# Paged attention: a different order of the steps of a round, and loads and splits moved across stage boundaries

## The edit

In the attention, the steps within a round are put in another order. TensorE's transposes and values move from i-2 and i-3 to i-3 and i-4, ScalarE's copies of them by one round as well. VectorE makes the key remainder ahead of normalising, and queries are split ahead of the waits for the keys and the scores, with a semaphore of their own for the load; the mask is made at the end of the sequence's second round. Across the boundaries: the lengths, the first sequence's queries and its new keys are loaded in `cached_qkv`; the first half of the output stage's first split is done in four pieces; the last product is computed in three passes of float32r, with the weights and `y3` split by ScalarE and VectorE during the last head group.

```diff
@@ PageTables / cached_qkv
+    def load_new(self, sp, b, queries, keys, q_done, done, qk):
+        mine = qk[bass.ds(b, 1), :, :].rearrange("o d n -> (o d) n")
+        sp.dma_start(queries, mine[:, HK * S:(HK + HQ) * S]).then_inc(q_done, 16)
+        sp.dma_start(keys[:, NPP, :, :].rearrange("p h s -> p (h s)"), mine[:, 0:HK * S]).then_inc(done, 16)
...
+                    if last and i == TT + 3:
+                        sp.wait_ge(x_kept, 16)
+                        sp.wait_ge(stored[0], 16 * ((m - 1) * PAIR // 4 + TT // 4 + 1))
+                        tables.load_new(sp, 0, x_res[:, 0, :], tables.keys_0, tables.q_in_0, tables.kq_in_0, qk)
@@ cached_attention, sync
-                    sp.dma_start(queries[:, slot, :], mine[:, KW:KW + HQ * S]).then_inc(done, 16)
-                    sp.dma_start(keys[slot][:, NPP, :, :].rearrange("p h s -> p (h s)"), mine[:, 0:KW]).then_inc(done, 16)
-                    if first and slot == 0:
-                        sp.dma_start(len_i[:, :], io["cache_len"].partition_broadcast(P)).then_inc(len_in, 16)
-                    else:
+                    if not (first and slot == 0):
+                        tables.load_new(sp, b, queries[:, slot, :], keys[slot], q_in[slot], done, qk)
                         tables.load_keys(sp, numbers, range(NPP), keys[slot], done, k_pages)
@@ scalar
+                if k % 4 == 0:
+                    if k == 0:
+                        act.wait_ge(q_in[slot], 16 * m + 16)
+                    nc.scalar.activation(half_heads(q_hi, slot, k // 4), half_heads(queries, slot, k // 4), ACT.Copy).then_inc(q_hi_ready, 1)
                 if k == 0:
                     act.wait_ge(kq_in[slot], LOADS * m + LOADS)
                 if not (isinstance(r, int) and r < 2):
                     act.wait_ge(scores_done, r - 1)
-                if k % 4 == 0:
-                    nc.scalar.activation(half_heads(q_hi, slot, k // 4), half_heads(queries, slot, k // 4), ACT.Copy).then_inc(q_hi_ready, 1)
...
                     split_hi(m, i)
-                    step_of(m, i - 4, first, late)
+                    step_of(m, i - 4, first, gather_new)
+                    step_of(m, i - 5, first, late)
                     step_of(m, i - 2, first, exponent)
-                    step_of(m, i - 3, first, gather_new)
-                    step_of(m, i - 5, first, later)
+                    step_of(m, i - 6, first, later)
@@ vector
+                    split_queries(m, i)
                     step_of(m, i - 2, first, mask_scores)
+                    split_lo(m, i)
                     step_of(m, i - 3, first, normalise)
-                    split_lo(m, i)
+                    if i % HK == 1:
+                        make_mask(m, i // HK)
@@ tensor
                     scores(m, i)
-                    step_of(m, i - 2, first, transposes)
-                    step_of(m, i - 3, first, values)
+                    step_of(m, i - 3, first, transposes)
+                    step_of(m, i - 4, first, values)
@@ output_ffn
+                        if start and hf == 0:
+                            for g in range(G):
+                                at = slice(g * S, (g + 1) * S)
+                                nc.scalar.activation(o_hi[:, halves[0], at], o_raw[0][:, halves[0], at], ACT.Copy).then_inc(first_hi, 1)
+                            continue
...
+                        if last and slot == 1:
+                            if i < EC:
+                                v.wait_ge(ffn_hi_ready, 1)
+                                v.tensor_tensor(w_lo[:, 0, i, :], w_ffn[:, i, :], w_hi[:, 0, i, :].bitcast(F32), ALU.subtract).then_inc(ffn_lo_ready, 1)
+                            else:
+                                split_y(i - EC)
...
-            pe.wait_ge(ffn_ready, 1)
+            pe.wait_ge(ffn_lo_ready, EC)
             for i in range(OT):
+                if i % EC == 0:
+                    pe.wait_ge(y_lo_ready, EC * (i // EC + 1))
...
                 for c in range(EC):
-                    mm = pe.matmul(p_out[:, i % 4, :], w_ffn[:, c, i % EC * P:(i % EC + 1) * P],
-                                   y3[:, c, tokens[i // EC]], start=(c == 0), stop=(c == EC - 1))
+                    to = slice(i % EC * P, (i % EC + 1) * P)
+                    mm = three_pass(pe, p_out[:, i % 4, :], w_hi[:, 0, c, to], w_lo[:, 0, c, to],
+                                    y_part(o_hi, i // EC * EC + c), y_part(o_lo, i // EC * EC + c), c == 0, c == EC - 1)
```

More of the change, by code:

```diff
@@ L837, in __init__ @@
         self.pages_f = sb("pages_f", [P, B * NPP])
+        self.len_i = sb("len4_i", [P, B], I32)
+        self.len_f = sb("len4_f", [P, B])
         self.rows = sb("rows", [P, B, NPP // 4], I32)
@@ L843, in __init__ @@
         self.table_in = sem("table_in")
+        self.len_ready = sem("len_ready")
         self.pages_ready = sem("pages_ready")
@@ L847, in __init__ @@
         self.kq_in_0 = sem("kq_in0")
+        self.q_in_0 = sem("q_in0")
     def page_numbers(self, nc, b):
@@ L859, in load_keys @@
                          k_pages[bass.ds(numbers[j], 1), :, :].rearrange("o d n -> (o d) n")).then_inc(done, 16)
+    def load_new(self, sp, b, queries, keys, q_done, done, qk):
+        mine = qk[bass.ds(b, 1), :, :].rearrange("o d n -> (o d) n")
+        sp.dma_start(queries, mine[:, HK * S:(HK + HQ) * S]).then_inc(q_done, 16)
+        sp.dma_start(keys[:, NPP, :, :].rearrange("p h s -> p (h s)"), mine[:, 0:HK * S]).then_inc(done, 16)
     def make_rows(self, v, cst):
-        v.wait_ge(self.table_in, 16)
+        v.wait_ge(self.table_in, 32)
+        v.tensor_copy(self.len_f[:, :], self.len_i[:, :]).then_inc(self.len_ready, 1)
         v.tensor_scalar(self.pages[:, :], self.pages[:, :], 0, PAGES - 1, ALU.max, ALU.min).then_inc(self.pages_ready, 1)
@@ L932, in _ @@
             sp.dma_start(tables.pages[:, :], io["block_table"].partition_broadcast(P)).then_inc(tables.table_in, 16)
+            sp.dma_start(tables.len_i[:, :], io["cache_len"].partition_broadcast(P)).then_inc(tables.table_in, 16)
             for bq in range(4):
@@ L1178, in cached_attention @@
         sem = lambda name: ctx.enter_context(nc.semaphore(name))
-        KW = HK * S
         NEW = 4
@@ L1188, in cached_attention @@
         rows, rows_now = tables.rows, tables.rows_now
-        len_i = sb("len4_i", [P, B], I32)
-        len_f = sb("len4_f", [P, B])
         mask = sb("mask", [P, 2, KEYS])
@@ L1204, in cached_attention @@
         ident = cst[:, C_ID:C_ID + P]
-        len_in = sem("len4_in")
         kq_in = (tables.kq_in_0, sem("kq_in1"))
+        q_in = (tables.q_in_0, sem("q_in1"))
         v_new_in = [sem(f"v_new_in{i}") for i in range(2)]
         vals_gathered = [sem(f"vals_gathered{i}") for i in range(2)]
-        len_ready = sem("len_ready")
+        carrier_ready = sem("carrier_ready")
+        len_f = tables.len_f
         rows_placed = tables.rows_placed
@@ L1233, in cached_attention @@
         wo_lo_ready = sem("wo_lo_ready")
-        LOADS = 16 * (NPP + 2)
+        LOADS = 16 * (NPP + 1)
         VALS = 16 * (NPP // 4)
@@ L1269, in body @@
                         sp.wait_ge(k_lo_ready, (b - 1) * HK)
-                    mine = qk[bass.ds(b, 1), :, :].rearrange("o d n -> (o d) n")
-                    sp.dma_start(queries[:, slot, :], mine[:, KW:KW + HQ * S]).then_inc(done, 16)
-                    sp.dma_start(keys[slot][:, NPP, :, :].rearrange("p h s -> p (h s)"), mine[:, 0:KW]).then_inc(done, 16)
-                    if first and slot == 0:
-                        sp.dma_start(len_i[:, :], io["cache_len"].partition_broadcast(P)).then_inc(len_in, 16)
-                    else:
+                    if not (first and slot == 0):
+                        tables.load_new(sp, b, queries[:, slot, :], keys[slot], q_in[slot], done, qk)
                         tables.load_keys(sp, numbers, range(NPP), keys[slot], done, k_pages)
@@ L1301, in hold_wait @@
                 nc.gpsimd.tensor_tensor(pool_carrier[:, n:n + 1], one, one, ALU.mult)
-            pool.wait_ge(len_ready, 1)
+            pool.wait_ge(carrier_ready, 1)
             def body(m, first):
@@ L1405, in _ @@
             _loop(act, 1, B // 2, lambda m: body(m, False))
-            for i in range(RB, RB + 5):
+            for i in range(RB, RB + 6):
                 if i - 4 < RB:
-                    late(LAST, i - 4)
+                    gather_new(LAST, i - 4)
+                if i - 5 < RB:
+                    late(LAST, i - 5)
                 if i - 2 < RB:
                     exponent(LAST, i - 2)
-                if i - 3 < RB:
-                    gather_new(LAST, i - 3)
-                later(LAST, i - 5)
+                later(LAST, i - 6)
         @block.vector
         def _(v):
[L1417 to L1420, removed]
+            v.memset(pool_carrier[:, :], 1.0).then_inc(carrier_ready, 1)
+            v.wait_ge(tables.len_ready, 1)
             def make_mask(m, slot):
@@ L1425, in make_mask, with split_queries @@
```

(57 more changed lines are left out.)

## The computation

```python
# B, S, HID = 32, 32, 512;  D, HQ, HK = 128, 32, 8;  PAGES, PSIZE, NPP = 64, 32, 16
q = rope(rmsnorm(x @ Wq.T)); k = rope(rmsnorm(x @ Wk.T)); v = x @ Wv.T
kc = k_cache[block_table].reshape(B, 512, HK, D)      # 16 pages of 32 keys a sequence
vc = v_cache[block_table].reshape(B, 512, HK, D)
k_all = concatenate([kc, k], axis=1)                  # 544 keys
v_all = concatenate([vc, v], axis=1)
valid = concatenate([arange(512) < cache_seqlens[:, None], ones], axis=1)
scores = where(valid, einsum('bqhd,bkhd->bhqk', q, repeat(k_all, 4)) * SCALE, -1e30)
o = einsum('bhqk,bkhd->bqhd', softmax(scores), repeat(v_all, 4))
y = einsum('bse,de->bsd', o.reshape(B, S, 4096), Wo)
out = x + y @ W.T + bias + lora(y)                    # the LoRA product is folded into W
```

## Where the time went without the edit

| what | number |
|---|---|
| median of three runs | 1731.97 us |
| the profiled execution: its own time, its span | 1728.07 us, 1726.0 us |
| busy share of the span: TensorE, its weight loads, VectorE, ScalarE, GpSimd | 95%, 81%, 65%, 55%, 22% |
| granted TensorE clock, mean | 0.984 |
| first scores of the attention start at; TensorE idle before | 888.94 us; 13.4 us |
| last values product of the attention ends at about | 1499.6 us |
| one sequence: 16 small matmuls of the new values (L1524), 1178.95 to the next scores at 1179.60 | 0.65 us |
| one group of four rounds: transpose of the new probabilities (L1502), 1185.35 to the next values at 1185.58 | 0.23 us |
| first split pass of the output stage: ScalarE (L1637), VectorE (L1659), one half | 1.92 us, 2.30 us |
| 24 matmuls of 512 columns in the output product, 1687.91 to 1693.59 us | 5.68 us |
| DMA share from 890 to 910 us, in four stretches of 5 us | 1.04, 1.04, 0.96, 0.94 |
| VectorE and ScalarE busy, 1480 to 1490 us | 8.80 us, 9.44 us |

### Its profile

One profiled execution on the slowest core, in us unless ns is written; L12 is line 12 of the kernel. 1 busy time (PEld: TensorE's weight loads), 2 busy tenths in 40 slices (PEclk: granted clock), 3 DMA queues, 4 the chain that ended last, 5 costly groups with the idle time before them and its releaser, 6 DMA issues. The chain is left out here.

```text
span 1726.0 us, 33897 instructions
## 1 busy us (share of the span) xinstructions
PE 1635.7 (95%) x10824; PEld 1405.3 (81%) x10824; DVE 1119.0 (65%) x2951; ACT 957.3 (55%) x2413; POOL 386.5 (22%) x371
## 2 busy tenths in 40 slices
PE   2897999999999899999959999999999999799999
PEld 2786888888888788888859999999999999677775
DVE  8404444554446557777758989999998998644442
ACT  3223233232332256767659999999999999612210
POOL 1000000000000156656532232233233223122210
PEclk9998999999999999999979999999999999899999
DMA  7631022201210433443579989989989998385401
GB/s 235 201 116 43 25 67 67 67 15 52 67 61 25 150 116 111 128 132 105 155 226 324 302 285 302 305 284 295 310 287 296 307 300 284 101 270 141 126 2 49
DMA packets 239259, 290.63 MB, mean 168 GB/s; under 512 B 18634, under 2 KB 182890, under 8 KB 239210
## 3 DMA queue, kind: packets, MB, share of 16 engines
q1 hardware_dynamic: 220778, 222.89, 41.0%
q0 software_dynamic: 18432, 67.12, 11.8%
HBM read 237.43 MB, written 50.41 MB: 167 GB/s over the span
## 5 line engine op out<-in xcount | busy, mean ns | idle before, releaser
L1517 PE MATMUL p_val<-probs_t,vals 128*128 128x128 f32 x2048 | 273.5, 277 | 0.9
L1517 PEld LDWEIGHTS p_val<-probs_t,vals 128*128 128x128 f32 x2048 | 248.7, 192 | 8.2 <-ACT x_res L1382 7.9
L1447 DVE CUSTOM_DVE_ANT_0 probs<-p_score,mask 128x544 f32<-128x544 f32 x256 | 184.4, 720 | 44.2 <-issue 40.0
L1350 ACT ACTIVATE probs<-probs,low 128x544 f32<-128x544 f32 x256 | 190.5, 744 | 14.4 <-DVE low L1447 14.4
L450 PE MATMUL p_score<-wo_hi,q_hi 128*128 128x288 f32 (+1 forms) x512 | 173.7, 339 | 14.1 <-DVE wo_lo L1435 13.4
L1025 POOL TENSOR_TENSOR w_lo<-w_raw,w_hi 128x512 fp32r<-128x512 f32 x44 | 57.6, 1313 | 565.9 <-DVE w_hi L1063 549.5
L1435 DVE TENSOR_TENSOR wo_lo<-keys,wo_hi 128x544 fp32r<-128x544 f32 x256 | 183.9, 719 | 0.0
L1345 ACT ACTIVATE wo_hi<-keys 128x544 fp32r<-128x544 f32 x256 | 165.7, 648 | 14.4 <-PE p_score L452 13.7
L450 PE MATMUL p_tile<-w_hi,y_hi 128*128 128x512 f32 x384 | 158.9, 414 | 4.6 <-PEq L463 2.4
L1496 PE MATMUL p_turn<-cst,probs 128*128 128x128 f32 x1024 | 156.8, 276 | 6.6 <-DVE probs L1456 3.5
L452 PE MATMUL p_tile<-w_hi,y_lo 128*128 128x512 f32 x384 | 152.4, 397 | 0.0
(11 more groups left out here) (204 smaller groups left out, 3585.6 us busy)
## 6 DMA issues: line engine op xcount, KB each, us to landing
keys<-in_k_pages SPq DMA_DIRECT2D x512, 128.0 KB, 4.3
qk_new<-stage SPq DMA_DIRECT2D x80, 256.0 KB, 2.3
x_res<-qk_new SPq DMA_DIRECT2D x32, 512.0 KB, 5.5
o_new<-x_res SPq DMA_DIRECT2D x32, 512.0 KB, 3.5
w_raw<-in_w_vkq_t SPq DMA_DIRECT2D x12, 1024.0 KB, 5.7
w_raw<-in_w_qkv_t SPq DMA_DIRECT2D x10, 1024.0 KB, 8.3
toep<-kpad SPq DMA_DIRECT2D x32, 256.0 KB, 4.4
w_raw<-in_w_dense_t SPq DMA_DIRECT2D x8, 1024.0 KB, 5.4
```

The source lines that it names most:

```text
L1350: nc.scalar.activation(probs[:, i % 8, :], probs[:, i % 8, :], ACT.Exp, bias=low[:, i % 4:i % 4 + 1], scale=-1.0, accum_out=total[:, i % 4 ...
L1447: v.tensor_tensor_reduce(out=probs[:, i % 8, :], in0=score_at(i % 2, slice(0, KEYS)), in1=mask[:, i // HK, :], scale=1.0, scalar=3e38, op0 ...
L1517: mm = pe.matmul(p_val[:, h, half * P:(half + 1) * P], vals[:, slot, c, k * D:(k + 1) * D], probs_t[:, i % 2, c, :], start=(c == 0 and hal ...
```

## On the chip

The edit hardly moved the run time (+0.31%).

The change made the kernel slightly slower. The median of 13 runs is 1736.75 us (1734.35 to 1738.08) against 1731.32 us (1727.96 to 1733.20) for 13 runs of the kernel before; the ratio is 1.0031, with a 95% interval of 1.0022 to 1.0039. The forecast was 1707 us. The profiled execution took 1739.78 us, with a span of 1737.7 us.

A forecast was written before the change was run, and what follows sets the result against it. The prediction took TensorE to nearly bound the paged attention. Savings of 14 us there, 5 at the start, 3 at the output stage and 3 in the last product sum to 25 us off 1732: 1707 us, between 1692 and 1723.

The forecast's parts named there:

- The attention rounds: Paged attention: under half of about 1.0 us TensorE waiting per sequence comes back, 0.45 us a sequence, 14 us in all.
- Transposes and values one round later: Attention rounds: gives the normalising a whole round of slack; no size of its own within the 14 us.
- the slack of the normalising: Attention rounds: a whole round gained from later transposes and values; no size of its own within the 14 us.
- Key remainders ahead of normalising: Attention rounds: lets scores start sooner; no size of its own within the 14 us.
- The rival in the prediction: Attention: ScalarE or VectorE already limits a round; one waits for the other, 0.6 us a sequence; 1740 us; slower, 0.05.
- slower: Whole kernel: the outcome that the change makes it slower, given a chance of 0.05.
- The start: Attention start: loading ahead lets first scores start about 7 us sooner; transfers take some back; 5 us counted.
- the next sequence's transfers: Attention start: with the DMA engines full, they take back some of the 7 us, leaving 5 us.
- The output stage: After attention: first half split in four, so less stands ahead of the first matmul, 3 us; last product, net 3 us.
- The last product: End of output stage: 27.48 us becomes 22.7 us in three passes, less about 1.5 us idle TensorE; net 3 us.

## Afterwards

### Why the prediction was wrong

The main cause first. The change moved VectorE's query remainder (the queries minus their high part) to the head of its round, in front of the masking of the finished scores. There it waits for ScalarE's high part of the queries, 0.43 us on average, twice a sequence. VectorE took its steps in the order of its program, so the mask waited too, although its scores were ready (in one such round at 1177.97 us, with VectorE idle from 1177.95; the mask began at 1179.17); TensorE's next scores need the score buffer that the mask empties, so TensorE waited as well. Putting the query remainder back behind the mask, with all else of the change left in, took the kernel from 1736.75 to 1708.77 us and a pair of sequences (one pass of the loop, 16 rounds) from 37.98 to 36.25 us: 28 us of loss, more than the forecast gain of 25. It is the wait and not the 0.69 us of work in front of the mask: with ScalarE's high part made a round earlier for three of four splits, and VectorE's order left alone, the three rounds that these splits had held up were as short as with the remainder behind the mask (2.91, 2.08 and 2.91 us), the one behind the fourth stayed long (2.38 for 2.08 us), and the kernel took 1725.30 us. (The kernel before took 1731.32, 1729.92 and 1730.52 us beside the three groups of runs, so differences between groups are good to about 1.5 us; by the ratios the 28 us are 27.)

- **The attention rounds, forecast 14 us gained, measured 13.3 us lost** (1723.4 us with only the loads, splits and last product changed, 1736.75 with the order of the rounds too). The step that failed is "No work is added or removed. But ScalarE and VectorE are busy over 90% of these stretches, so I expect under half of it back". It counted the work and gave the reorderings one price. The move of the queries got no term at all, although it was the only one that puts a wait for another engine in front of the step that TensorE waits for. The diff shows this: the new first step of the round begins with a wait for ScalarE, and the old first step, the mask, doesn't depend on it.
- **Transposes and values one round later** was rightly read, and the size of 14 us was nearly right for it alone: with only this added to the changes at the stage boundaries the kernel went from 1723.4 to 1710.05 us, 13.4 us. That the sizes meet is in part luck. In the steady state a sequence got 0.64 us shorter (a pair 37.50 to 36.2 us), over half of the 1.0 us of waits, where 0.45 us were forecast; the ends of the stage gave some back. The forecast named only the slack of the normalising, but TensorE's wait for ScalarE's copy of the finished values (5.5 us in 400) went as well as that for the probabilities (4.2 us). At the end, TensorE took 14.2 us from its last scores to the first output matmul instead of 13.0, and start and first pair together took 59.1 to 61.1 us in the four kernels with the later place and 57.4 and 57.8 us in the two with the old one and the same loads (one execution each).
- **Key remainders ahead of normalising** gave nothing that can be seen: pairs of 36.2 us without and 36.25 us with it, and with two smaller moves that came along.
- **The losses don't add.** Splitting the queries first cost 11.5 us on top of the old order (1723.4 to 1734.9) and 28 us on top of the new one. With queries first a pair takes 38.25 or 37.98 us, with the transposes in the old and in the later place; without it 37.50 or 36.2 us. With VectorE's wait there, the slack won for the transposes is worth a quarter of a microsecond a pair instead of 1.3.
- **The rival in the prediction** ("the new order makes one wait for the other by 0.6 us a sequence", 1740 us) had the right mechanism in its second half: one engine waits for the other, 0.43 us twice a sequence. That ScalarE or VectorE is already the real limit of a round is not shown: without that wait the same engines do a pair in 36.25 us. All of "slower" had a chance of 0.05. That its time came close is partly luck: its 19 us lost stand for a loss of 28 and a gain of 13 that it did not have. It wasn't followed into the diff, where a look at what each first step waits for would have raised its chance.
- **The start, forecast 5 us, measured about 1 to 2 us, not told apart from none by the times.** The first scores came 7.7 us sooner after the last projection matmul (20.2 to 12.5 us), but a wait of 3.8 us for the gathered values follows in the first sequence, and the projection stage took 1.4 us longer with the loads in it. The forecast named the next sequence's transfers as what takes some back, but priced them at 2 us. With the whole change, in the profiled execution, the first pair took 8.9 us longer, more than the 7.6 us of the earlier start.
- **The output stage, forecast 3 and 3 us, measured 5.7 us together.** Both terms were nearly right, 2.9 and 4.0 us. The first matmul came 2.9 us sooner after its block was reached (wait of 5.8 us for 8.7). The last product took 4.0 us less; this includes 1.43 us of idle TensorE, as forecast. Between the two 1.8 us went back, which the forecast did not have: 1.1 us in which TensorE, which starts sooner, waits for VectorE to empty a buffer while that still waits for the LoRA inputs, whose transfers did not start sooner, and about 0.5 us at the start, where its third and fourth groups of three matmuls took 1.28 and 0.88 us instead of 0.97 and 0.72 (the granted clock was 0.50 and then 0.86 from 1524 to 1528 us; before the change it was 0.60 and then 1.00 over the same stretch, 1510 to 1514 us).

So the terms for the output stage and the later transposes held (about 6 and 13 us), the start was too high by 3 to 4, and the missing term was 28.

### What to carry to other kernels

When a step is moved "ahead of waits", look at what the step itself waits for: on an engine that works in order, every step behind it inherits that wait. The step that another engine waits for should come first in the round, and a step that waits for a producer should stand behind one that gives the producer time. When one diff has several reorderings, give each its own term, and remember that slack gained in one chain may be worth little while another wait stands (here a quarter of a microsecond a pair instead of 1.3).

### What the runs showed of the hardware

A GpSimd instruction can hold up VectorE for its whole length. Near the end of the attention GpSimd makes a remainder of 2048 columns (kernel after, timeline):

```profile
1482.39 5.31 DVE L1442 TENSOR_TENSOR q_lo<-x_res,q_hi 128x512 fp32r<-128x512 f32 x1 [0.60 <-ACT q_hi L1353]
1482.62 4.52 POOL L1335 TENSOR_TENSOR wo_lo<-wo_raw,wo_hi 128x2048 fp32r<-128x2048 f32 x1
1487.63 0.71 DVE L1460 CUSTOM_DVE_ANT_0 probs<-p_score,mask 128x544 f32<-128x544 f32 x1
```

The query remainder, 0.69 us everywhere else, took 5.31 us and ended 0.56 us after the GpSimd instruction. In the kernel before it was the normalising, 4.82 us for 0.50, beside a GpSimd instruction of 4.54 us. With the query remainder and so the mask behind it, TensorE was idle for 4.64 us and its round took 8.01 us; with the normalising it was idle for 3.46 us and its round took 5.76.

The longer pause is 1.2 us of the 2.3 us that the last pair lost, and even these 2.3 us are no measure of the order of the steps: the granted clock after such a pause differs between executions. In the kernel with the old order of the rounds and the changed boundaries, normalising was held up at the same place and TensorE was idle for 3.46 us, as in the kernel before. Yet its round took 6.94 us and the next one 3.70 us (5.76 and 2.08 in the kernel before), and its last pair 41.5 us (39.3 before, 41.6 after the change). Its granted clock was 1.00 before the pause and 0.50 (1.2 GHz) from 1473 to 1476 us, where the kernel before kept 1.00; in the kernel after it was 0.69 from 1490 to 1494 us. Four transposes right behind the pause, in the kernel before and in that with the old order and the changed boundaries:

```profile
1472.20 0.65 PE L1496 MATMUL p_turn<-cst,probs 128*128 128x128 f32 x4 [3.46 <-DVE probs L1456]
...
1472.14 1.11 PE L1510 MATMUL p_turn<-cst,probs 128*128 128x128 f32 x4 [3.46 <-DVE probs L1469]
```

So the same pause of 3.46 us cost some 2.1 us more in one execution than in another. Why the clock fell in one and not in the other is open.

The Trainium skill, "SBUF — State Buffer", section "Who interferes with whom", says that VectorE and GpSimd share a pair of ports, that a VectorE instruction with two SBUF inputs contends with a GpSimd instruction that reads SBUF, and that the one that issues first holds the pair while the other fully blocks. The block over the whole length agrees with this trace. The order doesn't plainly: VectorE's record starts 0.23 us ahead of GpSimd's, and yet VectorE was the one blocked. (For the normalising in the kernel before, VectorE's record starts 0.03 us behind.) Records of GpSimd are rough, so this stays open.
